# Slot attention: coefficient copies on ScalarE, score scale folded into masks, running sums and Pool's exponents in other steps

## The chip, the cores and the metric

One core of a Trainium2 chip runs the whole program. The metric is the device time of one launch in microseconds. Engines: PE (TensorE, with its weight loads PEld), DVE (VectorE), ACT (ScalarE), Pool (GpSimd) and SP (SyncE, which issues the DMAs). They run unsynchronised, each in its own program order, and wait for one another on semaphores.

## The reference, cut to what matters

The program is a chain of four layers on x of 2 x 512 x 256: gated slot attention, an expert layer, a linear attention, the expert layer again. The change touches the first alone. Per head (16, each 128 wide) and time step it keeps two decaying states:

```python
gt = jnp.exp(g_t)
bw = b_t[:, :, None] * w_t
Sk = Sk * gt[:, :, None, :] + k_t[..., :, None] * bw[:, :, None, :]
Sv = Sv * gt[..., None] + bw[..., None] * v_t[:, :, None, :]
s = jnp.einsum('bhd,bhdm->bhm', q_t, Sk) * SCALE
a = jax.nn.softmax(s, axis=-1)
o_t = jnp.einsum('bhm,bhmd->bhd', a, Sv)
```

q, k, v, w come from a projection, a causal convolution of four taps and a silu; w is scaled to unit length, `g` is a log sigmoid, `beta` (`b_t`) a sigmoid.

## The kernel before, in words

`slot_attention` works head by head, and cuts the 512 time steps of both batches into NC = 4 chunks of 128. A step is one chunk n of one head h; there are 64. Inside a chunk the decays between two times are products of exponentials of running sums of `n` (the negated log decay), taken relative to mid points at block sizes 8, 16, 32 and 64 (`LEVELS`), so that scores are sums of masked matmuls. `c` is beta over the length of w, one value for each row; `c_far` is `c` with its partitions rearranged for the two larger block sizes.

`heads` calls each engine's step function (`pe_step`, `act_step`, `dve_step`, `pool_step`) in the same order of steps. The order within an engine is written out by hand, and there is no other scheduler. In one step:

- PE makes the score parts (L467 to 477), the state update (L485), turns the chunk's k and v (L408), forms k times q (`UR[:, 1]`, L413), sums and turns the score parts by 10 or 12 transposes (L493, released by DVE's `PT` products), turns the next chunk's factors (L423), multiplies back for the previous chunk (`pe_back`, L437 to 442, which counts `pe_P`), turns the weights `a` (L513), projects a piece of a coming head (L390) and makes the output (L453, L455).
- DVE multiplies the score parts into `PT` (L749, L751), updates `KV` (L757 or L761), runs three convolution steps (L664) placed between the others, takes the row maximum (L768) and turns it into the bias of the exponential (L770), masks k times q (`dve_A`, L700 and 701), copies the previous chunk's masked product into `PM` (L735 to 740), multiplies `aL`, `aS` and `aB` (L783 to 786), and finishes a piece with the silu (L677).
- ScalarE scales k and v by `c` (L560), takes the exponential (L628), copies the far blocks of `AL` (L579 to 581), scales the turned factors by `c` and `c_far` (L569, L571), copies `PM`'s far blocks (L588 to 590) and `Sk` (L638), and does a tanh (L546), the piece's copy (L530) and its first tap (L538).

Some work is done once a head, for the head that follows. In step n = 0 DVE does the sum of squares (`dve_sumsq`, L684 to 690) and the first running sum (`dve_sums` with which = 0: a floor, L715, and a scan over 1024 elements, L717, in place in `sum128`); in n = 1 the second scan (L719, in `sum8`); in n = 2 `dve_far`, three copies of eight elements (L706 to 708). Pool makes the exponents in n = 1 (`pool_exponents`, L840 to 851) and the reciprocal square root by Newton steps (`pool_newton`), and in n = 2 the base (`pool_base`, L859 to 864) and the products with w (`pool_products`, L874 to 881), which count `pool_X`; PE waits for that when it turns the next head's first factors in n = 3. ScalarE takes the exponentials of the factors in n = 1 and n = 2 (`act_exps`). SP loads `n` of the head after the next into `sum128` once all exponentials of the next head are done, which is in n = 2.

`pool_exponents` overwrites factors that `pe_back` of the head before still reads, so it waits for `pe_P` of that head's last chunk, and that is counted in the next head's step n = 0.

Of the kernel before, what the change touches and what calls it, by code (L numbers as in the profile page):

```python
# [46 lines left out]
BASE, START, END = 0, NL + 1, NL + 2  # L47


def constants():  # L50

    j, t = np.arange(P)[:, None], np.arange(P)[None, :]
    sums = np.zeros((P, NL + 3, P), np.float32)
    mask = np.zeros((P, NL + 1, P), np.float32)
    mid = t - t % SUB + SUB // 2
    sums[:, BASE] = 1.0 * ((j >= mid) & (j <= t)) - 1.0 * ((j > t) & (j < mid)) - 0.5 * (j == mid)  # L60
    mask[:, BASE] = (j // SUB == t // SUB) & (j <= t)
    half = np.zeros((P, NL, B, P // 2), np.float32)
    for n, size in enumerate(LEVELS):
        mid = t - t % (2 * size) + size
        sums[:, n + 1] = ((j >= mid) & (j <= t)) | ((j > t) & (j < mid))
        mask[:, n + 1] = (j // (2 * size) == t // (2 * size)) & (j % (2 * size) < size) & (t % (2 * size) >= size)
        half[:, n] = mask[:, n + 1].reshape(P, -1, 2, size)[:, :, 1].reshape(P, 1, P // 2)
    sums[:, START] = j <= t
    sums[:, END] = j > t
    before = (j < t).astype(np.float32)  # L70
    base = np.repeat(mask[:, BASE][:, None], B, axis=1)
    return np.concatenate([a.reshape(P, -1) for a in (np.eye(P, dtype=np.float32), before, half, base, sums, mask)], axis=1)


# [220 lines left out]
def slot_attention(nc, hT, w, consts, beta_rows, n_dram, o_dram, l_all, ahead):  # L295

    ident, half_mask, base_mask = consts["ident"], consts["half"], consts["base"]
    HALF, QTR = P // 2, P // 4
    NF = 2
    L32, L64 = NF, NF + 1  # L300
# [9 lines left out]
    with Phase(nc, "gsa") as ph:  # L310
# [26 lines left out]
        AB = ph.sb("AB", [P, B, P])  # L337
        PT = ph.sb("PT", [P, NL + 2, B, P])
        negmax = ph.sb("negmax", [P, B])
        bias = ph.sb("bias", [P, B])  # L340
        a = ph.sb("a", [P, B, D])
        l = ph.sb("l", [P, 2, B, NC])
        aL = ph.sb("aL", [P, NL, B, HALF])
# [16 lines left out]
            "taps_in taps_halved taps_set ones_set zeros_set half3_set keeps_set ahead_in n_in "  # L360
            "pe_S pe_St pe_kv pe_A pe_R pe_XR pe_P pe_ss pe_SkT pe_T pe_proj pe_Xend pe_O "
            "act_kv act_a act_AL act_far act_XR act_Sk act_Xend act_O act_piece act_tap act_tanh act_sq act_F "
            "dve_prod dve_KV dve_max dve_bias dve_A dve_PM dve_aF dve_conv dve_silu dve_ss dve_g1 dve_far "
            "dve_low dve_sum128 dve_sum8 "
            "pool_c pool_n pool_l pool_mid pool_E pool_X").split()}
        w_in = [ph.sem(f"w_in{n}") for n in range(2)]
# [187 lines left out]
        def act_rows(act, eh, en, ep, es):  # L554
# [5 lines left out]
                last = nc.scalar.activation(kv[:, en, b, :], BK[:, b, :], ACT.Copy, scale=c[:, ep, b, en:en + 1])  # L560
            last.then_inc(S["act_kv"], 1)

        def act_XR(act, eh, en, ep, es):

            act.wait_ge(S["dve_far"], eh + 1)
            after(act, S["pe_S"], es)
            for b in range(B):
                act.wait_ge(S["pe_XR"], 2 * es + b + 1)
                nc.scalar.activation(XR[:, b, 0:3, :].rearrange("p x d -> p (x d)"), V[:, b, 0:3 * D], ACT.Copy,  # L569
                                     scale=c[:, ep, b, en:en + 1])  # L570
                nc.scalar.activation(XR[:, b, 3, :], V[:, b, 3 * D:4 * D], ACT.Copy,  # L571
                                     scale=c_far[:, ep, b, en:en + 1]).then_inc(S["act_XR"], 1)

        def act_AL(act, es):

            act.wait_ge(S["pe_A"], es + 1)
            after(act, S["pe_S"], es)
            A = UR[:, 1]
            nc.scalar.activation(AL[0:HALF, L64], A[0:HALF, :, HALF:P], ACT.Copy)  # L579
            nc.scalar.activation(AL[HALF:HALF + QTR, L32, :, 0:QTR], A[0:QTR, :, QTR:HALF], ACT.Copy)  # L580
            nc.scalar.activation(AL[HALF + QTR:P, L32, :, QTR:HALF], A[HALF:HALF + QTR, :, HALF + QTR:P], ACT.Copy)\
                .then_inc(S["act_AL"], 1)

        def act_far(act, s):
# [34 lines left out]
        def act_step(act, h, n, hp, nxt, prev, silu, conv, piece, last_head):  # L619
            s, st = NC * h + n, (NC - 1) * h + n  # L620
            if nxt:
                act_rows(act, *nxt)
            act.wait_ge(S["dve_bias"], s + 1)
            after(act, S["pe_T"], s)
            if n == 0:
                after(act, S["pool_l"], h - 1)
            for b in range(B):
                last = nc.scalar.activation(a[:, b, :], UR[:, 0, b, :], ACT.Exp, bias=bias[:, b:b + 1], scale=SCALE,  # L628
                                            accum_out=l[:, hp, b, n:n + 1])
            last.then_inc(S["act_a"], 1)  # L630
            if nxt:
# [71 lines left out]
        def dve_far(dve, h, hp):

            dve.wait_ge(S["pool_c"], h + 1)
            nc.vector.tensor_copy(c_far[0:HALF, hp], c[0:HALF, hp])  # L706
            nc.vector.tensor_copy(c_far[HALF:HALF + QTR, hp], c[0:QTR, hp])
            nc.vector.tensor_copy(c_far[HALF + QTR:P, hp], c[HALF:HALF + QTR, hp]).then_inc(S["dve_far"], 1)
# [33 lines left out]
        def dve_step(dve, h, n, hp, nxt, prev, silu, conv, piece, last_head):  # L742
# [237 lines left out]
        def _(act):  # L980
            for piece in first_pieces:
# [20 lines left out]
        def _(dve):  # L1002
# [16 lines left out]
            for piece in first_pieces[:-1]:  # L1019
# [885 lines left out]
```

## Time and profile before

| | us |
|---|---|
| median of 3 runs | 1982.9 (1981.39 to 1983.15) |
| the profiled execution | 1982.47 |
| its span, first to last instruction | 1980.6 |
| PE busy | 1623.0 (82%) |
| DVE busy | 1247.5 (63%) |
| ScalarE busy | 903.2 (46%) |
| Pool busy | 603.1 (30%) |

The slot attention lies between about 80 and 1220 us of the span. Busy shares are means over stages that have different limits; for a change in one stage its own steps are to be read. A timeline line gives start, duration and operation, and in brackets how long the engine had been idle before it and who released it. A duration that the profile gives for an instruction includes what it waits for after it was issued.

### The profile page before, as it was taken

To read this page: it belongs to the slowest core of one execution; us is meant where nothing else is said; L and a number is where in the kernel's file an instruction comes from. 1 tells how busy PE (TensorE), PEld (TensorE's weight loads), DVE (VectorE), ACT (ScalarE), POOL (GpSimd) and SP (SyncE) were. 2 spreads that over 40 slices of the span, in tenths; PEclk is the share of its full clock that TensorE was granted. 3 is DMA by queue.
4 is the path that set the end of the run, shared out by engine and by line. 5 is a ranking of instruction groups with operands and counts; after the bars stand their busy time and mean duration, and the time that the engine had idled before them with its cause. 6 is when DMAs were issued, how large, how long until landed. Compare 5 with 4: busy or idle time off the path is not lost. (4 is left out here: it accounts for less than half of the span.)

```text
span 1980.6 us, 27011 instructions
## 1 busy us (share of the span) xinstructions
PE 1623.0 (82%) x8688; PEld 1210.7 (61%) x8688; DVE 1247.5 (63%) x2654; ACT 903.2 (46%) x2136; POOL 603.1 (30%) x725
## 2 busy tenths in 40 slices
PE   5447879887888788878887877797999877879998
PEld 2225667666776677667766774575666535756665
DVE  4266888888888888888888842344444313654442
ACT  3545666566656665666556633541222222222221
POOL 0072475447644764476447600220000000000000
PEclk9678999999999999999999888898999887979999
DMA  1600010100010000000100003710000010000000
GB/s 56 227 22 1 19 30 20 30 22 28 19 30 22 27 20 29 22 27 20 30 23 25 12 8 109 198 64 0 0 0 0 1 38 1 1 1 0 0 0 22
DMA packets 63897, 59.62 MB, mean 30 GB/s; under 512 B 12513, under 2 KB 58146, under 8 KB 62498
## 3 DMA queue, kind: packets, MB, share of 16 engines
q1 hardware_dynamic: 63778, 58.34, 9.8%
q8 instruction: 38, 0.62, 0.1%
q14 instruction: 81, 0.66, 0.1%
HBM read 40.50 MB, written 17.83 MB: 29 GB/s over the span
## 5 line engine op out<-in xcount | busy, mean ns | idle before, releaser
L664 DVE SCALAR_TENSOR_TENSOR gsa_raw<-gsa_pieceT,gsa_taps,gsa_raw 128x1022 f32<-128x1022 f32 (+2 forms) x192 | 290.3, 1512 | 14.4 <-ACT gsa_raw L538 14.0
L390 PE MATMUL gsa_V<-hT,gsa_weights 128*128 128x512 f32 x512 | 244.9, 623 | 62.1 <-DMA gsa_weights<-in_L_attn_a_Ww 27.0
L1321 PE MATMUL ffn_ps_up<-w_up,ffn_hc 128*128 128x512 f32 x512 | 236.3, 606 | 0.0
L493 PE MATMUL gsa_UR<-const,gsa_PT 128*128 128x128 f32 x736 | 112.2, 311 | 126.7 <-DVE gsa_PT L751 126.7
L390 PEld LDWEIGHTS gsa_V<-hT,gsa_weights 128*128 128x128 f32 x512 | 96.7, 199 | 172.0 <-issue 137.8
L493 PEld LDWEIGHTS gsa_UR<-const,gsa_PT 128*128 128x128 f32 x736 | 96.4, 161 | 135.2 <-DVE gsa_PT L751 135.2
L1387 ACT ACTIVATE ffn_tg<-ffn_ps_up 128x512 f32<-128x512 f32 x64 | 38.2, 598 | 298.0 <-PE ffn_ps_up L1321 298.0
L840 POOL TENSOR_TENSOR gsa_F<-gsa_sum 128x512 f32<-128x512 f32 x32 | 51.7, 1614 | 385.1 <-DVE gsa_sum L717 385.1
L1321 PEld LDWEIGHTS ffn_ps_up<-w_up,ffn_hc 128*128 128x128 f32 x512 | 94.1, 194 | 100.1 <-issue 100.1
L628 ACT ACTIVATE gsa_a<-gsa_UR,gsa_bias 128x128 f32<-128x128 f32 x128 | 45.9, 363 | 239.0 <-DVE gsa_bias L770 239.0
L1464 DVE SCALAR_TENSOR_TENSOR ffn_sg<-ffn_tg,ffn_ps_up 128x512 f32<-128x512 f32 x64 | 44.0, 687 | 143.1 <-ACT ffn_tg L1387 143.1
L1338 PE MATMUL ffn_ps_out<-w_down,ffn_rT 128*128 128x256 f32 x512 | 116.1, 386 | 1.4 <-ACT ffn_rT L1391 1.4
L1338 PEld LDWEIGHTS ffn_ps_out<-w_down,ffn_rT 128*128 128x128 f32 x512 | 99.1, 194 | 21.9 <-issue 6.7
L851 POOL TENSOR_TENSOR gsa_F<-gsa_sum 128x128 f32<-128x128 f32 x128 | 106.6, 866 | 0.0
L560 ACT ACTIVATE gsa_kv<-gsa_BK,gsa_c 128x256 f32<-128x256 f32 x128 | 53.9, 476 | 68.0 <-PE gsa_BK L408 68.0
L453 PE MATMUL gsa_B<-gsa_kv,gsa_PM 128*128 128x128 f32 x256 | 53.8, 304 | 34.3 <-DVE gsa_aB L786 32.2
L735 DVE COPY gsa_seen<-gsa_ones 128x1 f32<-128x1 f32 x128 | 19.7, 154 | 98.2 <-ACT gsa_PM L590 96.0
L546 ACT ACTIVATE gsa_tanh<-gsa_raw 128x1024 f32<-128x1024 f32 x64 | 67.3, 1052 | 30.0 <-DVE gsa_raw L664 29.6
L749 DVE TENSOR_TENSOR gsa_PT<-gsa_UL,gsa_F 128x128 f32<-128x128 f32 x256 | 55.8, 279 | 36.0 <-PE gsa_UB L477 16.5
L423 PE MATMUL gsa_V<-const,gsa_F 128*128 128x128 f32 x512 | 75.8, 297 | 0.3 <-ACT gsa_pieceT L530 0.3
L569 ACT ACTIVATE gsa_XR<-gsa_V,gsa_c 128x384 f32<-128x384 f32 x128 | 74.5, 582 | 1.6
L530 ACT ACTIVATE gsa_pieceT<-gsa_V 128x1024 f32<-128x1024 f32 x64 | 64.9, 1014 | 21.9 <-POOL gsa_taps L799 17.4
(266 smaller groups left out, 3995.0 us busy)
## 6 DMA issues: line engine op xcount, KB each, us to landing
n_scratch<-decay_n SPq DMA_DIRECT2D x16, 512.0 KB, 4.9
gsa_sum<-n_scratch SPq DMA_DIRECT2D x16, 512.0 KB, 3.8
o_scratch<-gsa_o SPq DMA_DIRECT2D x64, 128.0 KB, 2.0
gate_o<-o_scratch SPq DMA_DIRECT2D x8, 1024.0 KB, 5.3
gsa_weights<-in_L_attn_a_Wq SPq DMA_DIRECT2D x16, 128.0 KB, 2.4
gsa_weights<-in_L_attn_a_Wk SPq DMA_DIRECT2D x16, 128.0 KB, 2.4
gsa_weights<-in_L_attn_a_Wv SPq DMA_DIRECT2D x16, 128.0 KB, 2.5
gsa_weights<-in_L_attn_a_Ww SPq DMA_DIRECT2D x16, 128.0 KB, 2.8
```

Of the source, the lines that this page charges most:

```text
L390: last = nc.tensor.matmul(V[:, x], weights[:, hp, names.index(order[p]), k, :], hT[:, k, x * T:(x + 1) * T], start=k == 0, stop=k == KC - 1)
L423: last = nc.tensor.transpose(V[:, b, x * P:(x + 1) * P], F[:, ep, slot, en, b, :], ident)
L493: last = nc.tensor.matmul(UR[:, 0, b, :], PT[:, x, b, :], ident, is_transpose=True, start=x == 0, stop=x == parts - 1)
L530: nc.scalar.activation(pieceT[:, p % 2], V[:].rearrange("p b t -> p b t"), ACT.Copy).then_inc(S["act_piece"], 1)
L546: nc.scalar.activation(tanh[:], raw[:, p % 2], ACT.Tanh).then_inc(S["act_tanh"], 1)
L560: last = nc.scalar.activation(kv[:, en, b, :], BK[:, b, :], ACT.Copy, scale=c[:, ep, b, en:en + 1])
L569: nc.scalar.activation(XR[:, b, 0:3, :].rearrange("p x d -> p (x d)"), V[:, b, 0:3 * D], ACT.Copy, scale=c[:, ep, b, en:en + 1])
L664: nc.vector.scalar_tensor_tensor(raw[:, p % 2, :, back:T], pieceT[:, p % 2, :, 0:T - back], taps[:, hp, j, KW - 1 - back:KW - back], raw[: ...
L749: nc.vector.tensor_tensor(right(PT[:, x], size), together(UL[:, x], size), factor_right(hp, n, x), ALU.mult)
L851: last = nc.gpsimd.tensor_tensor(far_right(fp, n, x).rearrange("p b (k s) -> p b k s", s=size), far_mid(size)[:, blocks], far_blocks(sum12 ...
L1321: last = nc.tensor.matmul(ps_up[:, q % 2, c * EQ // 2:(c + 1) * EQ // 2, :], hc[:, par, k], W["up"][:, k, q * EQ + c * EQ // 2:q * EQ + (c ...
L1338: nc.tensor.matmul(ps_out[:, 0:HID], rT[:, par, c], W["down"][:, c], start=c == 0, stop=False)
```

## The change

The scale of the scores (`SCALE`) leaves the exponential and goes into the host's masks `half` and `base`, the ScalarE copies of `AL`'s far blocks and the copy of `Sk`; with it the bias multiply on DVE goes, and the exponential takes the negated maximum as it is. The `c_far` copies go from DVE to ScalarE, in n = 2 behind `act_exps`. The first running sum goes from n = 0 of the head before to n = 3 of the head before that, the second from n = 1 to n = 0. On Pool the exponents and Newton steps go from n = 1 to n = 0, the base and the products from n = 2 to n = 1.

```diff
@@ constants()
-    base = np.repeat(mask[:, BASE][:, None], B, axis=1)
+    base = np.repeat(mask[:, BASE][:, None], B, axis=1) * np.float32(SCALE)
+    half = half * np.float32(SCALE)
@@ slot_attention
+        def act_cfar(act, h, hp):
+
+            act.wait_ge(S["pool_c"], h + 1)
+            nc.scalar.activation(c_far[0:HALF, hp], c[0:HALF, hp], ACT.Copy)
+            nc.scalar.activation(c_far[HALF:HALF + QTR, hp], c[0:QTR, hp], ACT.Copy)
+            nc.scalar.activation(c_far[HALF + QTR:P, hp], c[HALF:HALF + QTR, hp], ACT.Copy).then_inc(S["act_cfar"], 1)
@@ act_XR
-            act.wait_ge(S["dve_far"], eh + 1)
+            act.wait_ge(S["act_cfar"], eh + 1)
@@ act_AL (and likewise the two copies below it)
-            nc.scalar.activation(AL[0:HALF, L64], A[0:HALF, :, HALF:P], ACT.Copy)
+            nc.scalar.activation(AL[0:HALF, L64], A[0:HALF, :, HALF:P], ACT.Copy, scale=SCALE)
@@ act_step
-            act.wait_ge(S["dve_bias"], s + 1)
+            act.wait_ge(S["dve_max"], s + 1)
...
-                last = nc.scalar.activation(a[:, b, :], UR[:, 0, b, :], ACT.Exp, bias=bias[:, b:b + 1], scale=SCALE,
+                last = nc.scalar.activation(a[:, b, :], UR[:, 0, b, :], ACT.Exp, bias=negmax[:, b:b + 1],
...
-                nc.scalar.activation(Sk[:].rearrange("p b d -> p (b d)"), B7[:, 0], ACT.Copy).then_inc(S["act_Sk"], 1)
+                nc.scalar.activation(Sk[:].rearrange("p b d -> p (b d)"), B7[:, 0], ACT.Copy, scale=SCALE).then_inc(S["act_Sk"], 1)
...
+            if n == 2 and not last_head:
+                act_cfar(act, h + 1, 1 - hp)
@@ dve_far is gone; dve_step
-            dve.wait_ge(S["dve_max"], s + 1)
-            nc.vector.tensor_scalar(bias[:], negmax[:], SCALE, None, ALU.mult).then_inc(S["dve_bias"], 1)
...
-            if n < 2 and not last_head:
-                dve_sums(dve, h + 1, n)
-            if n == 2 and not last_head:
-                dve_far(dve, h + 1, 1 - hp)
-
+            if n == 0 and not last_head:
+                dve_sums(dve, h + 1, 1)
+            if n == NC - 1 and two_on(h):
+                dve_sums(dve, h + 2, 0)
+
+
+        def two_on(h):
+            return not (isinstance(h, int) and h + 2 >= H)
@@ pool_step
-            if n == 1 and not last_head:
+            if n == 0 and not last_head:
                 pool_exponents(pool, h + 1, 1 - hp)
                 pool_newton(pool, h + 1, 1 - hp)
-            if n == 2 and not last_head:
+            if n == 1 and not last_head:
                 pool_base(pool, h + 1, 1 - hp)
                 pool_products(pool, h + 1, 1 - hp)
@@ before the first step: ScalarE behind act_rows, DVE behind dve_A
+            act_cfar(act, 0, 0)
...
-            dve_far(dve, 0, 0)
             dve.wait_ge(S["zeros_set"], 3)
             dve_A(dve, 0)
+            dve_sums(dve, 1, 0)
```

## Rows read from the trace of the kernel before

**Rows 1.** Waits, 200 to 1100 us: us in total, times, longest

```profile
PE gsa_UR L493 <- DVE gsa_PT L751: 121.0, 40, 5.9
```

**Rows 2.** Four steps of a head: n = 1, 2, 3, then 0 of the next

```profile
core 0: us, PE busy (x) PEld busy (x) DVE busy (x) ACT busy (x) POOL busy (x), PEclk, DMA share, GB/s
447.60:463.40 15.80, 13.29 (x87) 10.46 (x86) 14.87 (x31) 11.77 (x27) 15.56 (x12) 1.00 0.08 21
463.40:482.50 19.10, 12.57 (x84) 9.91 (x84) 17.31 (x32) 12.44 (x27) 17.92 (x26) 0.94 0.14 41
482.50:497.00 14.50, 12.70 (x73) 10.34 (x74) 11.02 (x27) 7.56 (x20) 2.67 (x3) 0.84 0.01 4
497.00:513.30 16.30, 16.30 (x116) 13.82 (x115) 13.54 (x32) 9.45 (x24) 0.00 (x0) 1.00 0.12 33
```

**Rows 3.** Timeline, n = 2: VectorE's copies, then Pool beside them (start, duration)

```profile
477.72 1.23 DVE L706 COPY gsa_c_far<-gsa_c 64x8 f32<-64x8 f32 x1
478.96 1.21 DVE L707 COPY gsa_c_far<-gsa_c 32x8 f32<-32x8 f32 x1
480.19 2.29 DVE L708 COPY gsa_c_far<-gsa_c 32x8 f32<-32x8 f32 x1
...
476.69 2.24 POOL L877 TENSOR_TENSOR gsa_F<-gsa_F,gsa_wT 128x512 f32<-128x512 f32 x1
...
478.89 1.26 POOL L877 TENSOR_TENSOR gsa_F<-gsa_F,gsa_wT 128x512 f32<-128x512 f32 x1
...
480.11 2.34 POOL L879 TENSOR_TENSOR gsa_F<-gsa_F,gsa_wT 128x1024 f32<-128x1024 f32 x1
```

**Rows 4.** Timeline, n = 1: a VectorE convolution, and Pool's first exponents

```profile
451.93 2.20 DVE L664 SCALAR_TENSOR_TENSOR gsa_raw<-gsa_pieceT,gsa_taps,gsa_raw 128x1020 f32<-128x1020 f32 x1
...
447.84 1.04 POOL L840 TENSOR_TENSOR gsa_F<-gsa_sum 128x512 f32<-128x512 f32 x1 [24.25 <-DVE gsa_sum L717]
451.95 1.10 POOL L841 TENSOR_TENSOR gsa_F<-gsa_sum 128x512 f32<-128x512 f32 x1
453.01 3.01 POOL L843 TENSOR_TENSOR gsa_F<-gsa_sum 128x512 f32<-128x512 f32 x2
455.99 1.89 POOL L846 TENSOR_TENSOR gsa_F<-gsa_sum 128x1024 f32<-128x1024 f32 x1
```

**Rows 5.** All 64 of the bias multiply: ns min/median/max, first and last start

```profile
L770 DVE TENSOR_SCALAR gsa_bias<-gsa_negmax x64: 168/170/557, 175.1 to 1205.6; 128x2 f32<-128x2 f32 x64
```

**Rows 6.** Groups by line, 0 to 1300 us: busy us, mean ns

```profile
L719 DVE TENSOR_TENSOR_SCAN gsa_sum<-gsa_keep,gsa_sum 128x1024 f32<-128x1024 bf16 x16 | 39.6, 2476 | 0.0
L717 DVE TENSOR_TENSOR_SCAN gsa_sum<-gsa_keep,gsa_sum 128x1024 f32<-128x1024 bf16 x16 | 36.7, 2292 | 0.6
...
L715 DVE TENSOR_SCALAR gsa_sum<-gsa_sum 128x1024 f32<-128x1024 f32 x16 | 11.0, 687 | 0.0
...
L580 ACT ACTIVATE gsa_AL<-gsa_UR 32x64 f32<-32x64 f32 x64 | 13.6, 212 | 0.7
```

**Rows 7.** Timeline, PE's transposes in n = 2 and n = 3

```profile
464.88 1.53 PE L493 MATMUL gsa_UR<-const,gsa_PT 128*128 128x128 f32 x12 [1.65 <-DVE gsa_PT L751]
...
484.04 2.82 PE L493 MATMUL gsa_UR<-const,gsa_PT 128*128 128x128 f32 x12 [5.90 <-DVE gsa_PT L751]
```

**Rows 8.** PE's last matmul before `pe_P` in n = 0; all of L686

```profile
503.62 0.66 PE L442 MATMUL gsa_UB<-gsa_aB,gsa_F 128*128 128x128 f32 x4
...
L686 DVE TENSOR_SCALAR gsa_ss<-gsa_ss x16: 171/172/172, 122.2 to 1099.3; 128x8 int32<-128x8 int32 x16
```

**Rows 9.** Pool: eight L851 uncontested; windows of Newton steps and of the base

```profile
110.39 3.39 POOL L851 TENSOR_TENSOR gsa_F<-gsa_sum 128x128 f32<-128x128 f32 x8
...
122.69:126.20 3.51, 2.57 (x13) 0.88 0.00 0
470.08:473.20 3.12, 2.96 (x4) 1.00 0.00 0
```

**Rows 10.** The page's DMA issues: KB each, us to landing

```profile
gsa_sum<-n_scratch SPq DMA_DIRECT2D x16, 512.0 KB, 3.8
```

More of the change, by code:

```diff
@@ L339, in slot_attention @@
         negmax = ph.sb("negmax", [P, B])
-        bias = ph.sb("bias", [P, B])
         a = ph.sb("a", [P, B, D])
@@ L362, in slot_attention @@
             "act_kv act_a act_AL act_far act_XR act_Sk act_Xend act_O act_piece act_tap act_tanh act_sq act_F "
-            "dve_prod dve_KV dve_max dve_bias dve_A dve_PM dve_aF dve_conv dve_silu dve_ss dve_g1 dve_far "
+            "dve_prod dve_KV dve_max dve_A dve_PM dve_aF dve_conv dve_silu dve_ss dve_g1 act_cfar "
             "dve_low dve_sum128 dve_sum8 "
@@ L578, in act_AL @@
             A = UR[:, 1]
-            nc.scalar.activation(AL[0:HALF, L64], A[0:HALF, :, HALF:P], ACT.Copy)
-            nc.scalar.activation(AL[HALF:HALF + QTR, L32, :, 0:QTR], A[0:QTR, :, QTR:HALF], ACT.Copy)
-            nc.scalar.activation(AL[HALF + QTR:P, L32, :, QTR:HALF], A[HALF:HALF + QTR, :, HALF + QTR:P], ACT.Copy)\
+            nc.scalar.activation(AL[0:HALF, L64], A[0:HALF, :, HALF:P], ACT.Copy, scale=SCALE)
+            nc.scalar.activation(AL[HALF:HALF + QTR, L32, :, 0:QTR], A[0:QTR, :, QTR:HALF], ACT.Copy, scale=SCALE)
+            nc.scalar.activation(AL[HALF + QTR:P, L32, :, QTR:HALF], A[HALF:HALF + QTR, :, HALF + QTR:P], ACT.Copy, scale=SCALE)\
                 .then_inc(S["act_AL"], 1)
@@ L701, in dve_A @@
             nc.vector.tensor_tensor(AB[:], A, base_mask, ALU.mult).then_inc(S["dve_A"], 1)
[L703 to L708, printed above, removed]
         def dve_sums(dve, fh, which):
@@ L883, in pool_step @@
         def pool_step(pool, h, n, hp, nxt, prev, silu, conv, piece, last_head):
-            taps_too = not (isinstance(h, int) and h + 2 >= H)
-            if n == 0 and taps_too:
+            if n == 0 and two_on(h):
                 pool_taps(pool, h + 2, hp)
-            if n == 1 and not last_head:
+            if n == 0 and not last_head:
                 pool_exponents(pool, h + 1, 1 - hp)
                 pool_newton(pool, h + 1, 1 - hp)
-            if n == 2 and not last_head:
+            if n == 1 and not last_head:
                 pool_base(pool, h + 1, 1 - hp)
```

## The prediction

> **What bounds the kernel now.** I read the busy shares by slice first: the slot attention fills the first three fifths of the span, and everything after it is untouched by the change. Then the list of waits over heads 1 to 14: the largest wait of the matrix engine (PE) is 121.0 us, for `PT` from VectorE (DVE) [rows 1]. The list says who is late, not why, so I cut one head into its four steps at the starts of the `PT` products and read the busy time of each [rows 2]. The steps n = 1, 2, 3, 0 last 15.8, 19.1, 14.5 and 16.3 us, 65.7 us a head, and DVE is busy for 14.87, 17.31, 11.02 and 13.54 of them. DVE's order is what sets the pace, except in n = 3, where PE was late.
>
> Why n = 2 is longest shows when DVE's and Pool's timelines are laid side by side [rows 3]. The three `c_far` copies last 1.23, 1.21 and 2.29 us for eight elements each. They start at 477.72, 478.96 and 480.19 and end at 478.95, 480.17 and 482.48. Pool's instructions end at 478.93, 480.15 and 482.45. Each copy waits for the Pool instruction in flight to end and is over 0.02 to 0.03 us after. The convolution (`raw` from `pieceT` and `raw`) shows the same in n = 1: issued at 451.93, it ends at 454.13, while Pool's L841 ends at 453.05, so it waits 1.1 and runs 1.1 us; Pool's next, L843, then takes its turn, two of them in 3.01 us, where the second alone takes 1.0 [rows 4]. So a DVE instruction of these kinds and a Pool instruction exclude each other and take turns. DVE instructions with one operand in PSUM (products of `PT`, `AL`, `aL`) do not wait.
>
> The Trainium skill (SBUF — State Buffer, Who interferes with whom) states this as a rule: a DVE instruction with two SBUF inputs, or one in a two-port mode, and a GpSimd one hold the shared pair exclusively, and the second fully blocks. The trace agrees to 0.03 us in the copies above. This rule speaks against moving Pool's long instructions into a step full of such DVE work.
>
> **The change part by part, per head.**
>
> *The bias multiply.* One DVE instruction per step goes. It lasts 0.17 us [rows 5], and the exponential waits for it: with its hand-over 0.2 us off each step. In n = 1 the multiply itself waits for Pool (maximum 557 ns against a median of 170), 0.4 us more. So 0.2, 0.6, 0.2, 0.2. The scale in the masks and in three ScalarE copies costs nothing: same instructions, same shapes.
>
> *`c_far` to ScalarE.* DVE loses 4.8 us in n = 2 (477.72 to 482.50). ScalarE gains three tiny copies at the 0.21 us of L580 [rows 6], 0.7 us, before its piece copy. ScalarE is busy for only 7.56 of the 14.5 us of n = 3 [rows 2], so I cost it at nothing; up to 0.7 us in n = 3 if that cover were gone. PE's 12 transposes after the long wait take 2.82 us against 1.53 for the same dozen in n = 2, at a granted clock of 0.84 in that step against 1.00 in n = 1 [rows 2, 7]; together with one convolution that waited behind Pool, the row maximum of n = 3 comes 1.35 us earlier.
>
> *The sums.* L715 and L717 (0.7 + 2.3 us) go from n = 0 to n = 3, L719 (2.3 us alone, 2.49 beside Pool) from n = 1 to n = 0 [rows 6]. The scan in n = 3 waits for the DMA of `n`; its median landing is 3.8 us after an issue at the end of n = 2 [rows 10], and the scan comes 12 us into n = 3, so it is covered by some 7 us.
>
> *Pool's exponents.* They start today with n = 1 (447.84) [rows 4]. Their new wait is for `pe_P` in n = 0; PE's last matmul of that ends at 504.28, 7.3 us into the step [rows 8], 7.1 with the `PT` products no longer late. From there Pool runs, at the durations of its uncontested instructions, L840 1.0, L841 1.1, L840 1.0, L841 1.1, twice L843 at 1.0, L846 1.85, eight L851 at 0.4, the Newton steps 3.5, the base 3.1, two L874 and two L877 at 1.2, L879 and L881 2.3 each [rows 3, 4, 9]. I walk the two queues through a head, taking turns. Times are from the step's start; where nothing is said of a wait they are those of the same step today, shifted by what came before.
>
> n = 0. DVE's `PM` copies end at 9.0 (9.3 today) and the sum of squares starts. L686, L688 and L690 are SBUF-to-SBUF `tensor_scalar`s like the bias multiply, only 8 wide; 0.17 us each while Pool is idle [rows 8], which is all the trace has of them. I take it that they take turns like the bias. L686 gets through at 9.2, L688 after Pool's second L840 (10.3), L690 after L841 (11.4): 1.9 us lost (0 if they don't take part, 2.9 if the first just misses). `aB` ends at 12.6. The silu waits for the second L843 (13.35) and ends at 14.5, L846 takes its turn until 16.3, the last convolution runs to 17.4, one L851 to 17.8, the scan to 20.0. Bottom up from the old length: 16.3 - 0.2 - 3.0 + 2.2 = 15.3, plus waits of 1.9 + 0.8 + 1.8 + 0.4 = 4.9: 20.2 us, with 0.3 either way for the miss. Before, 16.3.
>
> n = 1. 15.8 - 2.5 (scan) - 0.6 (bias) - 0.3 (light waits of silu and convolution) = 12.4. Pool finishes the L851s, does Newton from 3.8 to 8.5 and reaches L864 at 9.6; DVE's silu, issued at 10.1, waits until 11.55, and the convolution behind it for an L874: 1.4 + 1.2. 15.0 us; PE's and ScalarE's own round would allow 13.7.
>
> n = 2. 19.1 - 4.8 - 0.2 - 1.7 (waits of silu and convolution behind L874, L877) = 12.4. The first convolution waits 0.2 for an L877. Pool then waits for ScalarE's exponential of the base at about 11.0; the silu (10.2 to 11.35) is ahead, L881 follows, and the last convolution waits 2.3 for it: 14.9 us. `pool_X` comes at 13.7, before PE asks for it in n = 3.
>
> n = 3. 14.5 - 0.2 - 1.15 (rest of the earlier row maximum) - 0.7 (the wait for PE at its end, now filled) + 2.9 = 15.35, less 0.2 for an overlap of scan and issue: 15.1 us.
>
> The sum is 20.2 + 15.0 + 14.9 + 15.1 = 65.2 against 65.7: 0.5 us a head. The 7.6 us that leave DVE's critical list come back as waits behind Pool, mostly in n = 0. For heads 1 to 13: 6.5 us. Head 0: its exponents need no `pe_P`, start before its first step, and meet little in n = 0, and its scan is hidden in the prologue: 6 us. Head 14 has no scan in n = 3: 0.5 + 2. Head 15: four bias multiplies, 0.8. The prologue gains the three ScalarE copies ahead of the first products, -0.7. Together 15.1, rounded up to 16 for the case that the lock is missed rather than met. The profiled execution took 1982.47 us (span 1980.6 and 1.9 around it), 0.4 below the median of 1982.9. 1982.5 - 16 gives 1966.
>
> **Rivals.**
>
> *The sum of squares doesn't take turns.* Then n = 0 is 17.7: silu 11.3 to 12.4, convolution 13.4 to 14.5, scan 15.5 to 17.7. Pool falls behind instead, L864 into n = 2, n = 1 falls to PE's 13.9, n = 2 rises to 15.7. 17.7 + 13.9 + 15.7 + 15.1 = 62.4, 3.3 us a head, 43 for thirteen and 10 for the ends: 1930. For it: no row shows these three waiting. Against: the bias multiply, same operation and memory, does.
>
> The Trainium skill (VectorE: DVE Perf Modes, What auto-detection actually checks) says a single-source operation between SBUF tensors takes the two-port mode when the outermost dimension is even: 8 is. By that rule this rival falls, which no run here has shown.
>
> *The turns cost nothing more.* If Pool's work hid as it does not in n = 2 today, the steps would be 15.3, 13.7, 13.9 and 15.1, 58.0 us, 7.7 a head: about 1870. Against it stand the four waits in rows 3 and 4.
>
> *Slower: one more Pool instruction in front.* The place is the silu of n = 2. If it is issued 0.8 us later than walked, after the base exponential is done, L881 is ahead of it and 1.0 us is added. It takes a row maximum delayed in n = 1 and 2, as when PE has stood for 3.9 us before the transposes of n = 1 and does them in 2.82 instead of 1.53 us. With the missed turn in n = 0 (+0.5) and 0.5 carried by the slower clock, a head is 67.2, 1.5 over before: +20 for thirteen, -8 for the ends and head 0: 1994. It decides from 0.5 us a head on.
>
> *The change doesn't relieve DVE*, because the copies were only waiting in another's shadow: PE stood ready for 5.90 us for the `PT` behind them [rows 7], so no; I give it nothing.
>
> **How the numbers follow.** Walk as above, 1950 to 1987: 0.57, of which 0.44 below 1979. Sum of squares free, 1918 to 1950: 0.17. Turns free, below 1918: 0.06. Slower, above 1987: 0.20. A measurement of this kernel tells 0.2% from no change, 1979 to 1987. Faster 0.67, same 0.13, slower 0.20. The range, 1918 to 2000, leaves out the free turns and a part of the slow case.
>
> **What would show it.** No `c_far` on DVE, and the wait of PE for `PT` at n = 3 down from 5.9 to under 2 us. L688 and L690 at about 1.1 us instead of 0.17; if they stay at 0.17 the first rival holds. A kT silu and an L664 of 1018 in n = 0 some 0.8 and 1.8 us above 1.2. n = 0 the longest step at about 20 us, the others at about 15. Pool's L840 some 7 us into n = 0. The prediction is wrong if the head is under 63.5 or over 66.5 us, or if a step waits for the DMA of `n` or for `pool_X`.

## The result, and the profile after

| | before | after |
|---|---|---|
| median | 1982.14 us (1976.61 to 1983.15) | 1954.92 us (1950.87 to 1957.3) |
| profiled execution, its span | 1982.47, 1980.6 | 1953.23, 1951.4 |
| after by before | | 0.9868 [0.9845, 0.9891] |

27 us faster, where 16 were forecast. The page's busy times are nearly the same: VectorE lost 16.9 us of 1247.5, PE 6.7.

```profile
PE 1616.3 (83%) x8688; PEld 1199.0 (61%) x8688; DVE 1230.6 (63%) x2542; ACT 915.7 (47%) x2184; POOL 611.2 (31%) x725
```

The list of waits of after, 200 to 1100 us (us in total, times, longest). The first line is Pool's new wait for `pe_P`: Pool stands idle in it, and experiment 7 puts part of it to use. The second answers to [rows 1], 98.4 us where it was 121.0. Its longest wait is 4.1 instead of 5.9.

```profile
POOL gsa_F L843 <- PE gsa_UB L442: 241.7, 14, 17.9
...
PE gsa_UR L493 <- DVE gsa_PT L753: 98.4, 49, 4.1
```

Windows of head 9 of after, cut at the starts of the `PT` products as in [rows 2], here in the order n = 0, 1, 2, 3. Columns are the length after the stretch, then busy time and instructions of each engine, granted clock, DMA share and GB/s.

```profile
744.40:764.10 19.70, 14.96 (x104) 12.45 (x104) 17.01 (x31) 8.84 (x23) 12.45 (x9) 1.00 0.12 34
764.10:778.60 14.50, 12.81 (x76) 10.62 (x77) 11.94 (x29) 9.57 (x22) 13.32 (x25) 0.88 0.00 0
778.60:793.20 14.60, 14.03 (x95) 11.09 (x93) 13.47 (x29) 12.84 (x30) 10.59 (x5) 1.00 0.03 9
793.20:808.30 15.10, 12.96 (x85) 10.24 (x84) 12.91 (x29) 10.77 (x26) 0.42 (x2) 1.00 0.18 54
```

From `PT` to `PT` the steps are 19.6, 14.45, 14.6 and 15.15 us, 63.85 a head, where they were 16.3, 15.7, 19.1 and 14.5, 65.7. So n = 2 gave back 4.5 us and n = 1 gave 1.3; n = 0 took 3.3 and n = 3 took 0.65.

Why n = 0 is the longest shows when VectorE's and Pool's timelines of that step are laid side by side (start, duration, operation, idle before it). First VectorE:

```profile
753.57 0.15 DVE L693 TENSOR_SCALAR gsa_ss<-gsa_UB 128x8 f32<-128x8 f32 x1
753.76 1.07 DVE L695 TENSOR_SCALAR gsa_ss<-gsa_ss 128x8 int32<-128x8 int32 x1
754.75 0.16 DVE L697 TENSOR_SCALAR gsa_ss<-gsa_ss 128x8 f32<-128x8 f32 x1
754.94 0.96 DVE L699 TENSOR_SCALAR gsa_nwt<-gsa_ss 128x8 int32<-128x8 int32 x1
...
756.93 2.01 DVE L686 SCALAR_TENSOR_TENSOR gsa_kT<-gsa_tanh,gsa_raw 128x1024 f32<-128x1024 f32 x1
758.87 2.91 DVE L673 SCALAR_TENSOR_TENSOR gsa_raw<-gsa_pieceT,gsa_taps,gsa_raw 128x1018 f32<-128x1018 f32 x1
761.70 2.49 DVE L721 TENSOR_TENSOR_SCAN gsa_sum<-gsa_keep,gsa_sum 128x1024 f32<-128x1024 bf16 x1
```

Then Pool, which starts 7.15 us after the first `PT` product (744.50):

```profile
751.65 1.04 POOL L843 TENSOR_TENSOR gsa_F<-gsa_sum 128x512 f32<-128x512 f32 x1 [17.34 <-PE gsa_UB L442]
752.65 1.15 POOL L844 TENSOR_TENSOR gsa_F<-gsa_sum 128x512 f32<-128x512 f32 x1
753.76 1.04 POOL L843 TENSOR_TENSOR gsa_F<-gsa_sum 128x512 f32<-128x512 f32 x1
754.76 1.11 POOL L844 TENSOR_TENSOR gsa_F<-gsa_sum 128x512 f32<-128x512 f32 x1
755.83 2.03 POOL L846 TENSOR_TENSOR gsa_F<-gsa_sum 128x512 f32<-128x512 f32 x2
757.83 2.87 POOL L849 TENSOR_TENSOR gsa_F<-gsa_sum 128x1024 f32<-128x1024 f32 x1
760.66 5.90 POOL L854 TENSOR_TENSOR gsa_F<-gsa_sum 128x128 f32<-128x128 f32 x8
```

L695 ends at 754.83 with Pool's L843 (754.80), L699 at 755.90 with L844 (755.87), the silu of `kT` at 758.94 behind the second L846 (757.86), the convolution at 761.78 behind L849 (760.70). With only Pool's short Newton steps beside them these four last 0.17, 0.17, 1.22 and 1.27 us, as experiment 4 shows. It is the same turn-taking as in [rows 3, 4], now in the sum of squares too.

### The profile page after: what moved, and what is told of

It is laid out like the page before. It is cut to its first block and busy times, and to the rows that moved or that the text cites. A ratio compares the mean times of both kernels' runs of the same rounds, so it can differ in the third digit from the quotient of the medians.

```text
span 1951.4 us, 26943 instructions
## 1 busy us (share of the span) xinstructions
PE 1616.3 (83%) x8688; PEld 1199.0 (61%) x8688; DVE 1230.6 (63%) x2542; ACT 915.7 (47%) x2184; POOL 611.2 (31%) x725
## 5 line engine op out<-in xcount | busy, mean ns | idle before, releaser
L673 DVE SCALAR_TENSOR_TENSOR gsa_raw<-gsa_pieceT,gsa_taps,gsa_raw 128x1022 f32<-128x1022 f32 (+2 forms) x192 | 332.2, 1730 | 14.5 <-ACT gsa_raw L538 14.1
L493 PE MATMUL gsa_UR<-const,gsa_PT 128*128 128x128 f32 x736 | 104.7, 297 | 102.3 <-DVE gsa_PT L753 102.2
L493 PEld LDWEIGHTS gsa_UR<-const,gsa_PT 128*128 128x128 f32 x736 | 88.4, 151 | 113.3 <-DVE gsa_PT L753 113.2
L635 ACT ACTIVATE gsa_a<-gsa_UR,gsa_negmax 128x128 f32<-128x128 f32 x128 | 45.8, 363 | 199.7 <-DVE gsa_negmax L770 199.7
L843 POOL TENSOR_TENSOR gsa_F<-gsa_sum 128x512 f32<-128x512 f32 x32 | 36.7, 1148 | 267.4 <-PE gsa_UB L442 241.7
L854 POOL TENSOR_TENSOR gsa_F<-gsa_sum 128x128 f32<-128x128 f32 x128 | 92.8, 757 | 0.0
L737 DVE COPY gsa_seen<-gsa_ones 128x1 f32<-128x1 f32 x128 | 19.7, 154 | 99.7 <-ACT gsa_PM L597 97.5
L453 PEld LDWEIGHTS gsa_B<-gsa_kv,gsa_PM 128*128 128x128 f32 x256 | 38.1, 194 | 70.0 <-issue 67.5
L530 ACT ACTIVATE gsa_pieceT<-gsa_V 128x1024 f32<-128x1024 f32 x64 | 65.3, 1020 | 22.4 <-POOL gsa_taps L802 16.9
L538 ACT ACTIVATE gsa_raw<-gsa_pieceT,gsa_taps 128x1024 f32<-128x1024 f32 x64 | 73.6, 1149 | 4.7 <-DVE gsa_kT L686 3.9
```

The costliest lines, as they stand in the source:

```text
L453: last = nc.tensor.matmul(B6[:, 1, b, :], PM[:, b, :], kv[:, pn, b, D:2 * D], start=True, stop=pn == 0)
L493: last = nc.tensor.matmul(UR[:, 0, b, :], PT[:, x, b, :], ident, is_transpose=True, start=x == 0, stop=x == parts - 1)
L530: nc.scalar.activation(pieceT[:, p % 2], V[:].rearrange("p b t -> p b t"), ACT.Copy).then_inc(S["act_piece"], 1)
L538: nc.scalar.activation(raw[:, p % 2], pieceT[:, p % 2], ACT.Copy, scale=taps[:, hp, j, KW - 1:KW]).then_inc(S["act_tap"], 1)
L673: nc.vector.scalar_tensor_tensor(raw[:, p % 2, :, back:T], pieceT[:, p % 2, :, 0:T - back], taps[:, hp, j, KW - 1 - back:KW - back], raw[: ...
L854: last = nc.gpsimd.tensor_tensor(far_right(fp, n, x).rearrange("p b (k s) -> p b k s", s=size), far_mid(size)[:, blocks], far_blocks(sum12 ...
```

## The experiments

Ratios are against the kernel before on the same chip in the same session; its medians were 1982 to 1984. Where lines are named, they are those of the kernel after, as printed in its profile.

**1. `c_far` on ScalarE, and nothing else of the change.**

```diff
@@ kernel before, dve_step
-            if n == 2 and not last_head:
-                dve_far(dve, h + 1, 1 - hp)
@@ act_step
+            if n == 2 and not last_head:
+                act_cfar(act, h + 1, 1 - hp)
```

> The kernel before with the c_far copies on ScalarE and nothing else changed. Theory (VectorE and Pool take turns, and each head has two queues that must both fit): n = 2 loses the 4.8 us of the copies, but VectorE then meets Pool's products again in n = 3, and PE waits there for pool_X, which comes 7 to 9 us into the step instead of 2.3: n = 3 grows from 14.5 by 3 to 5 us. Gain 0 to 2 us a head, 1955 to 1985. Rival (the copies are the whole cost, nothing else is late): 15 times 4.8 less, about 1910, with no wait of PE's L423 for Pool.

1986.7 us, ratio 1.0026 [1.0011, 1.0042], just above the time expected: nothing gained, a little lost. The windows of n = 2 and n = 3, then PE's timeline in that n = 3, then the line of it in the list of waits (200 to 1100 us):

```profile
532.20:546.50 14.30, 12.12 (x82) 9.65 (x83) 12.57 (x30) 9.85 (x25) 13.12 (x23) 1.00 0.03 9
546.50:566.90 20.40, 14.22 (x78) 11.83 (x77) 13.84 (x28) 10.72 (x26) 8.45 (x6) 0.83 0.12 34
```

```profile
554.66 1.97 PE L423 MATMUL gsa_V<-const,gsa_F 128*128 128x128 f32 x8 [5.11 <-POOL gsa_F L881]
```

```profile
PE gsa_V L423 <- POOL gsa_F L881: 71.3, 14, 5.1
```

n = 2 falls from 19.1 to 14.3 us, just the 4.8 of the copies. But the 4.8 us were also time in which Pool got on with its products. With n = 2 shorter they run 8 us into n = 3, PE stands 5.1 us for `pool_X` before it can turn the next factors, and the granted clock is 0.83 in the step, as it was before (0.84): n = 3 is 20.4 here, and 19.0 to 20.5 from head to head, instead of 14.5. The gain is there and is given back one step later.

**2. The change without its Pool part.** The two conditions in `pool_step` as before.

```diff
@@ pool_step
-            if n == 0 and not last_head:
+            if n == 1 and not last_head:
                 pool_exponents(pool, h + 1, 1 - hp)
...
-            if n == 1 and not last_head:
+            if n == 2 and not last_head:
                 pool_base(pool, h + 1, 1 - hp)
```

> The changed kernel with Pool's four functions back in n = 1 and n = 2; bias multiply, c_far and sums as changed. Theory: n = 0 falls from 19.6 to about 15.4 (sum of squares at 0.17 each, silu and convolution at 1.2), n = 1 and n = 2 are near 14, but pool_X comes about 10 us into n = 3 and PE's L423 waits for it, so n = 3 is about 20: 64 us a head, 1950 to 1965, as the changed kernel. Rival (Pool's place costs nothing, the gain is VectorE's shorter list): no wait for pool_X, 1955 as well but with all steps about equal at 16. Rival 2 (the turns in n = 0 are the only loss): 15 times 4 us less, 1895.

1956.55 us, ratio 0.9868 [0.9845, 0.989], the steps 19.55, 14.37, 14.63 and 15.15 (head 2): the changed kernel over again. Its list of waits has the same line for Pool:

```profile
POOL gsa_F L843 <- PE gsa_UB L442: 241.4, 14, 17.5
```

The time is inside the 1950 to 1965 that I expected, but by luck: n = 0 did not fall to 15.4, n = 3 did not grow to 20, and the mechanism behind the number was wrong. Pool's program order is the same under either condition, as nothing of Pool's lies between, and Pool isn't in step with the others: it starts when its semaphores let it. [rows 4] had this in brackets: `[24.25 <-DVE gsa_sum L717]`, Pool idle for 24 us for the first scan. What started Pool earlier, 7.15 us into n = 0 and no longer at the start of n = 1, is that scan's move to n = 3 (with the scans back, in experiment 8, Pool starts 0.2 us into n = 1 again); the Pool part of the diff does nothing. So this is the changed kernel run twice, and one thing differs all the same: n = 1 is 15.9 and 16.3 us in heads 1 and 4 of the one and 16.2 in heads 3 and 8 of the other, where most heads have 14.4. Which heads meet a turn badly differs from run to run.

**3. The change with `c_far` back on VectorE.**

```diff
@@ dve_step
+            if n == 2 and not last_head:
+                dve_far(dve, h + 1, 1 - hp)
```

> The changed kernel with the three c_far copies back on VectorE at the end of n = 2. Theory (the copies cost what they wait for Pool): Pool's L884 is over when the last convolution ends, so they last 0.17 us each, 0.5 us a head, 8 us in all: 1958 to 1966. Rival (a copy of eight elements over shifted partitions is slow by itself, 1.2 to 2.3 us): 4.7 us a head, about 2025.

1987.52 us, ratio 1.0022 [1.0007, 1.0037]. The whole gain is gone, and by neither theory: the copies hardly meet Pool. All 16 of the third copy (ns min, median, max; first and last start; of all 48 one, in head 14, lasts 2.33 us), then VectorE's first product of head 4, behind an n = 3, PE just after, and the window of that n = 0:

```profile
L708 DVE COPY gsa_c_far<-gsa_c x16: 164/164/166, 162.4 to 1148.0; 32x8 f32<-32x8 f32 x16
```

```profile
430.61 0.89 DVE L749 TENSOR_TENSOR gsa_PT<-gsa_UL,gsa_F 128x128 f32<-128x128 f32 x4 [1.27 <-issue]
```

```profile
431.88 2.40 PE L493 MATMUL gsa_UR<-const,gsa_PT 128*128 128x128 f32 x10 [3.05 <-DVE gsa_PT L751]
```

```profile
430.60:452.00 21.40, 18.21 (x104) 15.17 (x104) 16.73 (x30) 8.67 (x22) 12.22 (x9) 0.84 0.11 31
```

The copies cost about 0.5 us in n = 2 (15.2 instead of 14.6). Then, at the end of this n = 3, VectorE is idle for 1.27 us for no release that the trace shows, PE stands 3.05 us for `PT`, and does ten transposes in 2.40 us; the step's clock is 0.84. In the kernel after the same ten follow a stand of 1.7 us and take 1.31:

```profile
425.03 1.31 PE L493 MATMUL gsa_UR<-const,gsa_PT 128*128 128x128 f32 x10 [1.68 <-DVE gsa_PT L753]
```

That n = 0 takes 21.6 us instead of 19.6. Heads vary between 65.2 and 69.5 us, 66.4 in the middle: the three copies, half a microsecond of VectorE, have cost 2.5. The idle time, 0.86 to 1.27 us, stands in front of heads 4, 6, 8, 10 and 12 alone, where the kernel's loop over pairs of heads starts its next round; the n = 0 behind it takes 21.0 to 24.8 us. Experiment 5's kernel has it in front of the same heads, 0.96 to 1.17 us, and its n = 0 stays at 19.6, so it explains the loss only in part. Where it comes from stays open; no run takes it apart.

**4. Newton steps ahead of the exponents on Pool.** They need L699 of `dve_sumsq`, so Pool cannot begin before the sum of squares is through.

```diff
@@ pool_step
             if n == 0 and not last_head:
-                pool_exponents(pool, h + 1, 1 - hp)
                 pool_newton(pool, h + 1, 1 - hp)
+                pool_exponents(pool, h + 1, 1 - hp)
```

> The changed kernel with Pool's Newton steps ahead of the exponents in n = 0, so that Pool waits for the sum of squares before its first long instruction. Theory: L695 and L699 fall from 1.07 and 0.96 to 0.17 us (1.8 us), the kT silu and the convolution behind it meet instructions of 0.2 us instead of 1.0 and 1.85 (some 2 us), the scan meets a 1.0 us one; the exponents start some 6 us later and take more turns in n = 1. n = 0 about 16.5, n = 1 about 15, 61 to 62.5 us a head against 63.8: 1915 to 1940. Rival (the sum of the turns is the same wherever Pool stands): 1955.

1920.34 us, ratio 0.9681 [0.9663, 0.9698], inside the range expected: 35 us less than the kernel after, by the order of two calls. VectorE in n = 0:

```profile
424.40 0.17 DVE L695 TENSOR_SCALAR gsa_ss<-gsa_ss 128x8 int32<-128x8 int32 x1
424.48 0.17 DVE L697 TENSOR_SCALAR gsa_ss<-gsa_ss 128x8 f32<-128x8 f32 x1
424.68 0.17 DVE L699 TENSOR_SCALAR gsa_nwt<-gsa_ss 128x8 int32<-128x8 int32 x1
...
425.92 1.22 DVE L686 SCALAR_TENSOR_TENSOR gsa_kT<-gsa_tanh,gsa_raw 128x1024 f32<-128x1024 f32 x1
427.06 1.27 DVE L673 SCALAR_TENSOR_TENSOR gsa_raw<-gsa_pieceT,gsa_taps,gsa_raw 128x1018 f32<-128x1018 f32 x1
428.25 2.29 DVE L721 TENSOR_TENSOR_SCAN gsa_sum<-gsa_keep,gsa_sum 128x1024 f32<-128x1024 bf16 x1
```

Every wait of the two timelines above is gone, and n = 0 is 15.3 us instead of 19.6, where my walk without waits had 15.3. The steps are 15.3, 14.2, 14.4 and 17.35. The last is the price: Pool is later, and PE stands for `pool_X` again (list of waits).

```profile
PE gsa_V L423 <- POOL gsa_F L884: 37.0, 14, 2.7
```

**5. The change with a bias multiply put back** (by 1.0, since the scale is in the masks).

```diff
@@ dve_step
+            dve.wait_ge(S["dve_max"], s + 1)
+            nc.vector.tensor_scalar(bias[:], negmax[:], 1.0, None, ALU.mult).then_inc(S["dve_bias"], 1)
```

> The changed kernel with the bias multiply back between the row maximum and the exponential (by 1.0, since the scale is in the masks). Theory: 0.2 us a step on the chain, and in n = 2 the multiply takes a turn of its own behind a Pool product, up to 1.2 us: 1.0 to 2.0 us a head, 1970 to 1985. Rival (only its length counts): 64 times 0.2, 1968. Rival 2 (hidden): 1955.

2002.15 us, ratio 1.0109 [1.0069, 1.0149]: 47 us for 64 instructions of two elements a partition, 3.0 a head over heads 1 to 13. One in n = 2, in VectorE's timeline, and Pool's product beside it:

```profile
474.65 1.87 DVE L773 TENSOR_SCALAR gsa_bias<-gsa_negmax 128x2 f32<-128x2 f32 x1
```

```profile
473.16 3.33 POOL L885 TENSOR_TENSOR gsa_F<-gsa_F,gsa_wT 128x1024 f32<-128x1024 f32 x1
```

Pool's ends at 476.49, the multiply at 476.52. The exponential waits for it, and n = 2 is 16.5 instead of 14.6 (15.8 in four of the thirteen heads). Most heads have 1.2 us more in n = 1 as well, where everything is shifted so that the silu, ahead of the next product in most heads of the kernel after, comes behind it and waits for it. The mechanism was as expected, the size larger: 1970 to 1985 was forecast.

**6. Pool's exponents released by the sum of squares instead of `pe_P`.** The order of work is the change's; Pool starts 2 to 3 us later.

```diff
@@ pool_step
             if n == 0 and not last_head:
+                pool.wait_ge(S["dve_ss"], h + 2)
                 pool_exponents(pool, h + 1, 1 - hp)
```

> The changed kernel with one wait more: Pool's exponents, in their old order ahead of the Newton steps, wait for the sum of squares. Theory: L695 and L699 at 0.17 us, so 1.8 us less; the silu, the convolution and the scan of n = 0 each still meet an instruction of 1.0 us: n = 0 about 17.4; Pool is some 5 us later in n = 1, which its wait for ScalarE in n = 2 takes up for the most part. 62 to 63 us a head, 1930 to 1945, between the changed kernel and the one with the Newton steps first. Rival (the sum of squares is not what costs; the Newton steps' place is): 1955.

1947.42 us, ratio 0.9807 [0.9779, 0.9835], just above the 1930 to 1945 expected. n = 0 is 17.05 us, within 0.4 of what I expected, and all 16 of L695 are back at 0.17:

```profile
L695 DVE TENSOR_SCALAR gsa_ss<-gsa_ss x16: 171/172/172, 122.0 to 1067.7; 128x8 int32<-128x8 int32 x16
```

So letting the three tiny instructions through, with what Pool's later start spares behind them (the silu is at 1.22 us again), is worth 2.5 us of n = 0. But of the 36 us that fourteen heads would make only 7.5 arrive by the medians, 12 by the ratios: n = 2 is 15.5 us in some heads and 17.5 in others, and n = 3 is at times 16.45. The first convolution of n = 2 in head 6 and in head 7:

```profile
584.10 2.85 DVE L673 SCALAR_TENSOR_TENSOR gsa_raw<-gsa_pieceT,gsa_taps,gsa_raw 128x1022 f32<-128x1022 f32 x1
...
647.91 1.27 DVE L673 SCALAR_TENSOR_TENSOR gsa_raw<-gsa_pieceT,gsa_taps,gsa_raw 128x1022 f32<-128x1022 f32 x1
```

It lies ahead of the row maximum. In head 6 it waits 1.6 us for the base (L867, 583.91 to 585.88), and that n = 2 takes 17.5; in head 7 it doesn't, and 15.5 is enough. Pool's delay has gone on into a step where it was not wanted.

**7. Newton first, and the exponents split.** The idle Pool of n = 3 and early n = 0 is put to use: two of the exponents' five parts (`TAIL` and `FAR_R`) overwrite slots that the previous head has finished with sooner, so they wait for `dve_aF` and `pe_Xend` and not for `pe_P`. ScalarE takes the exponentials in the new order.

```diff
@@ pool_step, pool_early is L849 and L854 with its own waits
             if n == 0 and not last_head:
-                pool_exponents(pool, h + 1, 1 - hp)
+                pool_early(pool, h + 1, 1 - hp)
                 pool_newton(pool, h + 1, 1 - hp)
+                pool_exponents(pool, h + 1, 1 - hp)
@@ pool_early
+            after(pool, S["dve_aF"], NC * (fh - 1))
+            after(pool, S["pe_Xend"], (NC - 1) * (fh - 1))
```

> The kernel with the Newton steps first, and Pool's exponents split: TAIL and FAR_R, which the multiply back of the head before does not read, run at the start of n = 0 without the wait for pe_P; then Newton, then F8, F16 and FAR. Theory: 5.2 us of Pool's work move into its idle time before the sum of squares, so pool_X comes some 5 us earlier and PE's wait of 2.66 us for it in n = 3 goes: n = 3 from 17.35 to 15.15, 59.0 to 60 us a head, 1885 to 1905. Rival (the early instructions delay the convolution ahead of the row maximum in n = 0 by as much): 1920.

1882.14 us, ratio 0.9486 [0.9464, 0.9509], the best of all, 3 us below the range expected and 3.7% under the kernel after. Windows of n = 0, 1, 2, 3, then Pool at the start of that n = 0:

```profile
402.60:417.90 15.30, 14.10 (x99) 11.87 (x100) 13.11 (x32) 7.73 (x21) 11.84 (x16) 1.00 0.04 11
417.90:431.60 13.70, 12.27 (x82) 9.66 (x81) 11.82 (x29) 10.19 (x24) 12.99 (x16) 1.00 0.13 36
431.60:446.30 14.70, 14.11 (x96) 11.28 (x94) 13.58 (x27) 13.13 (x31) 13.21 (x7) 1.00 0.03 9
446.30:461.50 15.20, 12.94 (x84) 10.24 (x84) 13.01 (x30) 10.84 (x25) 0.41 (x2) 1.00 0.17 52
```

```profile
402.88 1.89 POOL L842 TENSOR_TENSOR gsa_F<-gsa_sum 128x1024 f32<-128x1024 f32 x1 [10.15 <-DVE gsa_sum L719]
404.74 4.89 POOL L847 TENSOR_TENSOR gsa_F<-gsa_sum 128x128 f32<-128x128 f32 x8
```

These two parts now run in the first 7 us of n = 0, where VectorE mostly multiplies and copies from PSUM; the two convolutions there last 1.59 and 1.45 us instead of 1.27. The head is 58.9 us, the clock is 1.00 in all four steps, PE waits 53.8 us for `PT` (54.1 in experiment 4) where it waited 98.4, and never for `pool_X`: n = 3 is 15.15 us where experiment 4 had 17.35.

**8. The change with the running sums where they were** (first in n = 0, second in n = 1; `c_far` on ScalarE, no bias multiply).

```diff
@@ dve_step
-            if n == 0 and not last_head:
-                dve_sums(dve, h + 1, 1)
-            if n == NC - 1 and two_on(h):
-                dve_sums(dve, h + 2, 0)
+            if n < 2 and not last_head:
+                dve_sums(dve, h + 1, n)
```

> The changed kernel with the two running sums back in n = 0 and n = 1 of the head before (the c_far copies on ScalarE and no bias multiply stay). Theory: Pool starts only when the first sum is there, at the start of n = 1, so pool_X comes 9 us into n = 3 and PE waits for it: the kernel before less its bias multiply, 0 to 1.2 us a head: 1965 to 1987. Rival (the place of the sums is indifferent, what counts is VectorE's shorter list): 1955.

1984.93 us, ratio 1.0013 [0.9996, 1.0031], as expected: no gain. The steps are 16.3, 15.0, 14.0 and 20 to 22 us, with experiment 1's wait, a little longer:

```profile
PE gsa_V L423 <- POOL gsa_F L882: 88.6, 14, 6.3
```

**Read together.** Take any one of the three parts out, and the whole gain is gone or worse: the whole is 0.9868, without the copies' move 1.0022, without the sums' move 1.0013, without the bias removal 1.0109, the copies' move alone 1.0026. The copies' move frees 4.8 us, but Pool's products must be done before n = 3, which takes the earlier scan; and Pool running earlier lays its products over the row maximum of n = 2, so the bias multiply must not be there. How three copies of 0.16 us undo the gain is the part that stays open. The worths of parts, each taken out of the full version, add up to some 107 us (0.0154 + 0.0145 + 0.0241 of 1982) and are not shares of 27.

## Why the prediction was right or wrong

**The walk of the two queues held.** It is the step of the prediction that carried the sum. n = 0: start of Pool 7.1 us in, measured 7.15; the sum of squares loses 1.9 us, measured 1.7 (`aB` is done at 12.5 here and at 10.85 in experiment 4; L695 and L699 wait, where I had the second and third); `aB` done at 12.6, measured 12.5; silu at 14.5, 14.4; convolution at 17.4, 17.3; scan at 20.0, 19.7. n = 2: silu issued at 10.2, measured 10.2; the last convolution waits 2.3 us, measured 3.39 less 1.1 to 1.3; `pool_X` at 13.7, measured 13.6 (792.19 less 778.56):

```profile
788.74 1.22 DVE L686 SCALAR_TENSOR_TENSOR gsa_qT<-gsa_tanh,gsa_raw 128x1024 f32<-128x1024 f32 x1
789.88 3.39 DVE L673 SCALAR_TENSOR_TENSOR gsa_raw<-gsa_pieceT,gsa_taps,gsa_raw 128x1018 f32<-128x1018 f32 x1
```

```profile
789.54 2.65 POOL L884 TENSOR_TENSOR gsa_F<-gsa_F,gsa_wT 128x1024 f32<-128x1024 f32 x1 [3.00 <-ACT gsa_F L616]
```

n = 3: 15.1, measured 15.15. The rule behind it, that these instructions and Pool's exclude each other and take turns, is shown by experiment 4: with Pool's long instructions out of the way the same instructions fall to 0.17, 1.22 and 1.27 us. The Trainium skill (VectorE: DVE Perf Modes, What auto-detection actually checks) put the sum of squares among the instructions that wait. The trace agrees: L695 and L699 last 1.07 and 0.96 us in head 9, and L697, which passes there in 0.16 us, lasts 1.02 in heads 3, 7 and 13, where L695 gets through in 0.17. There the second and third wait, as I had it. All 16 of L697 (ns min, median, max):

```profile
L697 DVE TENSOR_SCALAR gsa_ss<-gsa_ss x16: 157/159/1018, 122.4 to 1072.5; 128x8 f32<-128x8 f32 x16
```

With the 1.7 us the first rival (1930 us) fell. The signs named in the prediction came too: n = 0 is the longest step, PE's wait for `PT` in n = 3 fell from 5.9 to 1.5 us, and the head, 63.85 us, lies inside the 63.5 to 66.5 that were given, at its lower end.

**The miss is in the size of the head's gain:** 0.5 us forecast, 1.8 measured over heads 1 to 13 (23.6 us between their row maxima, not 6.5). Head 9 is 1.35 us under the 65.2 of my walk: 0.6 of it in n = 0, 0.55 in n = 1 and 0.25 in n = 2, less 0.05 in n = 3. The single term that was mis-sized most is "1.4 + 1.2" in n = 1. The silu was to be issued 10.1 us into the step and to wait for the base (L867) until 11.55. In head 11 it was issued at 10.2, but the base ended at 11.2, since Pool had begun its Newton steps at 2.4 us and not at 3.8; the silu waited 0.9 us and the convolution behind it 1.0:

```profile
900.74 1.97 POOL L867 TENSOR_TENSOR gsa_F<-gsa_sum,gsa_mid 128x1024 f32<-128x1024 f32 x1
...
901.70 2.09 DVE L686 SCALAR_TENSOR_TENSOR gsa_vT<-gsa_tanh,gsa_raw 128x1024 f32<-128x1024 f32 x1
903.72 2.28 DVE L673 SCALAR_TENSOR_TENSOR gsa_raw<-gsa_pieceT,gsa_taps,gsa_raw 128x1018 f32<-128x1018 f32 x1
```

In head 9 the silu was issued at 11.1. PE had stood 3.35 us for `PT` in front of twelve transposes and done them at the slow level of the clock, 2.82 us. After the same stand head 11 had them in 1.53:

```profile
765.62 2.82 PE L493 MATMUL gsa_UR<-const,gsa_PT 128*128 128x128 f32 x12 [3.35 <-DVE gsa_PT L753]
...
893.04 1.53 PE L493 MATMUL gsa_UR<-const,gsa_PT 128*128 128x128 f32 x12 [3.35 <-DVE gsa_PT L753]
```

The late silu met the end of the base (775.21, the base ends at 775.31) and lasted 1.22 us without a wait, so the step is as long as in head 11: 14.45 against 14.4. A microsecond of the slow clock cost nothing there. In heads 1 and 4, as slow, the silu came 0.08 and 0.29 us behind the start of the next product (L877), lasted 2.27 and 2.06 us, and the step took 15.9 and 16.3: a turn is met or missed by a tenth of a microsecond, and it decides 1.5 to 1.9 us of that step. In n = 0, 0.2 us is my bottom-up sum (20.2) against my own walk (20.0), and the rest small terms of the walk: the scan waited 0.2 us, where I had 0.4.

**Ends.** Head 0 gave 4.6 us (6 forecast). Head 14 lost 0.6 (66.4 against 65.8) where 2.5 were to be gained: I took it that without a scan n = 3 would be shorter by it. Its window shows VectorE busy for 5.37 of 15.6 us, so VectorE does not set it; PE's 11.02 us at a clock of 0.80 are the longest. It had been 15.4 us before the change, and reading that step would have told. Its n = 1 and n = 2, at 16.0 and 15.6 us, are also longer than in the heads before. The prologue cost 1.5 us, 0.7 forecast. Head 15 gave 0.3 (0.8 forecast) up to its last step, and 2.8 us came from there on, almost all in layers that the change doesn't touch; no run explains them, and the runs of either kernel differ by more (6.5 us).

```profile
1114.10:1129.70 15.60, 11.02 (x73) 10.61 (x71) 5.37 (x22) 5.13 (x18) 0.19 (x1) 0.80 0.03 9
```

**What was right for the wrong reason.** "*Pool's exponents.* They start today with n = 1" had the time right and the cause wrong: not the step number of the call but the first scan held them, as the bracket in [rows 4] says. The times of the walk don't depend on it, so the number wasn't hurt; experiment 2 shows the error. "*The bias multiply*", 0.2 + 0.6 + 0.2 + 0.2, was costed in the old order. In the new one it is worth 3.0 us a head (experiment 5), since Pool's products lie over it. The forecast for the whole doesn't rest on this either, but anyone who had ranked the parts by my terms would have dropped the wrong one. The 4.8 us of `c_far` are exact for n = 2 (experiment 1) and nothing for the kernel without the earlier scan.

**The slower rival** had the right place and didn't come: the silu of n = 2 was issued at 10.2 us, ahead of L884. The mechanism is real: in experiment 6 one Pool instruction in front of a convolution makes n = 2 17.5 us instead of 15.5. The case of free turns (1870) is nearly what experiment 7 reaches, 58.9 us a head against its 58.0, by moving Pool's work rather than by changing the rule.

## What to carry to other kernels

Lay VectorE's and Pool's timelines side by side before costing an edit on either: an instruction of two elements can cost as much as the Pool instruction it has to wait for, and Pool's long ones belong where VectorE reads PSUM. A step number on an engine that runs on its own is no schedule; read in the bracket of its first instruction which semaphore released it. When edits free time in one step, ask what used that time (here Pool's products), and judge a part by taking it out of the full version, not by adding it to the old one.

## What the runs showed of the hardware that was not expected

Of three `tensor_scalar`s back to back that take turns with Pool, not all wait: in head 9 the first and third do (1.07 and 0.96 us) and the second passes in 0.16 us right behind the first, in heads 3, 7 and 13 the first passes and the others wait (1.02 and 1.03 us). In either case the sum of squares loses 1.7 us.

The same stand of PE is not always followed by the same clock. After 3.35 us twelve transposes took 2.82 us in four heads of the kernel after, 1.53 in four and 1.84 to 2.45 in four; in experiment 5 ten took 1.31 us, the fast level, after stands of 2.74 to 2.95 us, in experiment 3 2.40 us after 3.05. After stands of 1.7 us or less every group in every run was fast (at most 1.31 us for ten, 1.53 for twelve).

VectorE was idle for about 1 us with nothing in the trace to release it, where a loop over pairs of heads starts its next round, in the kernels of experiments 3 and 5 and not in the kernel after; it stays unexplained.
